# All weight groups from 2 on built on GpSimd, half-row transposes for groups 4 to 8, and the first tile's norm moved: a fused deformable convolution and mixture of experts on eight Trainium2 cores

## The chip, the cores and the metric

The kernel runs on all 8 cores of one Trainium2 chip, each core on one image of the batch of 8. The metric is the device time in microseconds of the slowest core; the median of the runs shown is 58.01 us.

## The reference

What every core computes for its image x (64 channels, 16 by 16 pixels, 256 tokens), cut to what matters:

```python
def bilinear_sample(img, py, px):          # img: 8 channels of one group
    y0, x0 = floor(py), floor(px)
    wy1, wx1 = py - y0, px - x0
    wy0, wx0 = 1 - wy1, 1 - wx1
    return (gather(y0, x0) * wy0 * wx0 + gather(y0, x0 + 1) * wy0 * wx1
            + gather(y0 + 1, x0) * wy1 * wx0 + gather(y0 + 1, x0 + 1) * wy1 * wx1)

v = ln_c(x)                                # norm over channels
off  = conv3x3(v, w_off) + b_off           # 8 groups x 9 taps x (y, x)
attn = softmax(conv3x3(v, w_attn) + b_attn, over the 9 taps)
samp = bilinear_sample(v, base_y + off_y, base_x + off_x)      # 8 groups x 9 taps x 8 channels
x = x + einsum('gnkhw,gkhw,ognk->ohw', samp, attn, w_out) + b_out
t = tokens(x)                              # 256 x 64
y = ln_t(t)
p = softmax(y @ gate_w + gate_b); top 2 of 16 experts, renormalised -> dispatch
hidden = silu(y @ w1[e]) * (y @ w2[e])     # 16 experts, 128 hidden
t = t + sum over e of dispatch[e] * (hidden @ w3[e])
```

All of it is in fp32.

## The kernel before, in words

Tokens lie on the partitions: two tiles of 128 tokens. Each tile has nine units (one per tap of the convolution), 18 in all, taken in pairs as nine **groups** n = 0 to 8; group 4 holds the last unit of tile 0 and the first of tile 1. Sampling is done by matrix product: for each token, group and tap a row of 64 weights over a window of 4 image rows by 16 columns (zero but for four places) is multiplied with the windows of the image; there are five overlapping windows, and the right one is picked afterwards. A group goes through this pipeline, whose order on each engine is written out by hand:

1. **Build.** One instruction multiplies row factors by column factors into `wgt[n % 4]` (`build_weights`, line 286), 128 x 1024 numbers. VectorE builds groups 0, 1, 4 and 6 (0 and 4 in two halves), GpSimd 2, 3, 5, 7 and 8 (`POOL_GROUPS`). The row factors come from VectorE's `row_weights` (line 518), in nine pieces (`WROW_PIECES`); for GpSimd they lie in SBUF, since it can't read PSUM.
2. **Transposes** on TensorE (line 980): eight 128 x 128 ones per group, four per unit, each unit into its own PSUM bank. Unit u waits for its weights and for the evacuation of unit u - 2.
3. **Evacuation** on ScalarE (line 805): two copies of 128 x 512, one per unit, into `wgt_t`.
4. **Products** (line 999): `wgt_t` times the windows, 16 matmuls of 64 weight columns and 80 moving columns, which the profile lists as 32 records. Group n writes banks 4 and 5 or 6 and 7, so it waits for the picks of group n - 2.
5. **Base copy** on ScalarE (`first_window`, line 797), window 0 into `samp`; then four predicated copies on VectorE (`pick`, line 573) overwrite it where a later window is due.

TensorE issues transposes of group n + 1, then products of group n, and so on. Behind products 5 it transposes the samples of tile 0 (`tail_transposes`, line 1013), behind transposes of group 7 the last unit (`tail_last`, line 1023), behind products 6 it multiplies by w_out (`tail_conv`, line 1033). VectorE then adds the residual and normalises (`residual_norm`: lines 583 to 597, with a power on GpSimd, line 382), its last step is y of tile 0; TensorE transposes y between products 7 and 8 (line 1039), ScalarE copies it out (`y_first`, line 821). After products 8 come the gate (line 1045) and the experts in nine steps: `hidden` (line 1063) on TensorE, silu on ScalarE (line 899), `hid` on VectorE (line 688), `expert_out` (line 1078), scaling (lines 701 to 719). Tile 1's tail runs between the first steps of the experts. ScalarE loads the table for silu once, at a dummy activation behind the base copy of group 4 (line 888).

Of the kernel before, what the change touches and what calls it, by code (L numbers as in the profile page):

```python
# [24 lines left out]
P = 128  # L25
B, C, H, W = 8, 64, 16, 16
G, CG, KK = 8, 8, 9
# [27 lines left out]
EVAC_BUFS = 4  # L55

# [7 lines left out]
WROW_PIECES = ((0, 2), (2, 4), (4, 6), (6, 8), (8, 9), (9, 10), (10, 12), (12, 14), (14, 18))  # L64
POOL_GROUPS = (2, 3, 5, 7, 8)
WROW_HOME = (0, 9)
# [30 lines left out]
def block_kernel(nc, x_tokens, w_pos, w_xl, positions, small, w_out, gate, gate_bias, w1, w2, w3, out):  # L97
    with ExitStack() as ctx:
# [55 lines left out]
        wgt_t = [sb(f"wgt_t{i}", [P, PAIRS, P]) for i in range(EVAC_BUFS)]  # L154
# [38 lines left out]
        ROW_BANKS, ROW_COLS = (0, 1), (3 * SAMPLES, 2 * SAMPLES)  # L193
# [8 lines left out]
        LAST_COLS = slice(0, P)  # L202
# [35 lines left out]
        s_base = sem("s_base")  # L238
        s_share = sem("s_share")
# [32 lines left out]
        def row_factors(first, last):  # L272

            if first // 2 in POOL_GROUPS:
                return wrow[:, G * first:G * last, :]
            j = first // KK
            col = ROW_COLS[j] + ROWS * G * (first - WROW_HOME[j])
            return banks[:, ROW_BANKS[j], col:col + ROWS * G * (last - first)].rearrange("p (s r) -> p s r", r=ROWS)
# [49 lines left out]
        def _(pool):  # L328
# [68 lines left out]
            col_distances(1, 2)  # L397
            build(5)
            first_shares()
# [40 lines left out]
        def _(dve):  # L440
# [82 lines left out]
            def soft(j, step):  # L523
# [19 lines left out]
                if step == "ashare":  # L543
                    dve.wait_ge(done, SOFT["arec"])
                    if j == 1:
                        dve.wait_ge(s_wrow, 5)
# [15 lines left out]

            def pick(n):

                dve.wait_ge(s_base, n + 1)
# [198 lines left out]
        def _(act):  # L764
# [35 lines left out]

            def evacuate(u):
# [3 lines left out]
                nc.scalar.activation(wgt_t[u % EVAC_BUFS][:], banks[:, TR_BANK + u % 2, :]  # L805
# [7 lines left out]
            def tail_last(j):  # L813
                act.wait_ge(s_st, 2 * j + 2)
                nc.scalar.activation(samp_t[0:C, j, OSTEPS - 1, :], banks[0:C, OUT_BANKS[j], LAST_COLS],
# [54 lines left out]
            first_window(0)  # L870
# [4 lines left out]
            exponentials(1)  # L875
            for n in range(1, GROUPS):
                if n + 1 < GROUPS:
                    evacuate(2 * n + 2)
# [294 lines left out]
```

## Time and profile before

| | |
|---|---|
| median of 3 runs | 58.01 us (58.0 to 58.13) |
| the profiled execution | 57.98 us |
| its span, slowest core | 56.2 us (cores: 55.4 to 56.2) |
| TensorE busy | 49.7 us (88%) |
| VectorE busy | 42.7 us (76%) |
| ScalarE busy | 29.8 us (53%) |
| GpSimd busy | 24.7 us (44%) |

The span runs from the first to the last instruction of the core; the 1.8 us between it and the time lie outside. PE is TensorE's matmul side, PEld its weight loads, DVE VectorE, ACT ScalarE, POOL GpSimd. Starts are microseconds from the start of the span.

### The profile page before, as it was taken

The page shows a single profiled execution, that of the slowest core. Times are in us where ns is not written, and L with a number is a line of the kernel's source. Part 1 is how long each engine was busy: PE and PEld are TensorE (multiplying, and loading weights), DVE is VectorE, ACT ScalarE, POOL GpSimd, SP SyncE. Part 2 cuts the span into 40 slices and gives each one's busy share as a digit, 9 for nine tenths or more (in the row PEclk, how much of TensorE's full clock was granted, in tenths as well). Part 3 has the DMA queues.
Part 4 walks back from the last instruction along what each step waited for, and adds up shares of the span by engine and source line. Part 5 has one row for each costly group of instructions (what it writes and reads, how often), then busy time and mean ns, then how long its engine had stood idle before and what let it go on. Part 6 is the DMA issues. An engine that isn't in the chain of part 4 may idle for free.

```text
span 56.2 us, 2069 instructions; the slowest of 8 cores (55.4 to 56.2 us)
## 1 busy us (share of the span) xinstructions
PE 49.7 (88%) x808; PEld 42.1 (75%) x808; DVE 42.7 (76%) x152; ACT 29.8 (53%) x68; POOL 24.7 (44%) x41
## 2 busy tenths in 40 slices
PE   2999999977979999999999998999999999799500
PEld 1678599845968888989898986997888988578300
DVE  3844769998999899995726287689978899996860
ACT  0440403899999999974998173148042244213200
POOL 4349002939999287699100030003030784628100
PEclk9999999999999999999999999999999999999985
DMA  0594308999930000000000000000000000010001
GB/s 0 107 121 103 127 0 192 251 210 187 315 96 12 12 0 0 0 0 0 17 0 0 0 12 0 0 0 0 12 0 0 0 12 6 0 23 0 0 6 23
DMA packets 1554, 2.59 MB, mean 46 GB/s; under 512 B 772, under 2 KB 1160, under 8 KB 1416
## 3 DMA queue, kind: packets, MB, share of 16 engines
q1 hardware_dynamic: 1248, 2.07, 15.6%
q10 hardware_dynamic: 296, 0.39, 4.6%
q8 instruction: 6, 0.10, 0.7%
q14 instruction: 4, 0.03, 0.2%
HBM read 2.39 MB, written 0.07 MB: 44 GB/s over the span
## 4 chain that ended last, share of the span: by engine, by line
PE 63%; DVE 18%; ACT 9%; issue 5%; DVEq 0%
PE banks L999 18%; PE banks L980 12%; PE banks L1063 12%; PE banks L915 8%; PE banks L1078 5%; ACT silu L899 3%; PE banks L1033 3%; DVE samp L573 2%; ACT wgt_t L805 2%; PE banks L942 2%; DVE partial L719 1%; DVE hid L688 1%; DVE hrow L494 1%; ACT hcol L840 1%; DVE wcount L486 1%
## 5 line engine op out<-in xcount | busy, mean ns | idle before, releaser
L573 DVE COPY_PREDICATED samp<-beyond,banks 128x128 f32<-128x128 uint32 x36 | 10.7, 301 | 3.5 <-ACT samp L797 2.6
L999 PE MATMUL banks<-win,wgt_t 128*64 128x80 f32 x288 | 11.9, 236 | 0.3 <-ACT wgt_t L805 0.3
L999 PEld LDWEIGHTS banks<-win,wgt_t 128*64 128x64 f32 x288 | 10.5, 137 | 1.9 <-issue 1.2
L980 PE MATMUL banks<-ident,wgt 128*128 128x128 f32 x72 | 10.0, 280 | 0.7 <-DVE wgt L286 0.3
L286 POOL TENSOR_TENSOR wgt<-wrow,hcol 128x1024 f32<-128x1024 f32 x5 | 9.6, 1931 | 2.2 <-DVE banks L518 1.3
L805 ACT ACTIVATE wgt_t<-banks 128x512 f32<-128x512 f32 x18 | 9.8, 588 | 1.2 <-PE banks L980 1.2
L899 ACT ACTIVATE silu<-banks 128x512 f32<-128x512 f32 (+1 forms) x9 | 5.0, 550 | 10.3 <-PE banks L1063 10.3
L1063 PE MATMUL banks<-y_ch,w12s 64*128 64x128 f32 x128 | 9.4, 284 | 0.0
L980 PEld LDWEIGHTS banks<-ident,wgt 128*128 128x128 f32 x72 | 7.7, 141 | 2.0 <-DVE wgt L286 0.8
L1063 PEld LDWEIGHTS banks<-y_ch,w12s 64*128 64x128 f32 x128 | 7.9, 187 | 0.4
L915 PE MATMUL banks<-warm 128*128 128x256 bf16 x30 | 6.3, 381 | 1.1 <-DVE warm L441 1.1
L1078 PE MATMUL banks<-w3s,hid 128*64 128x64 f32 x128 | 5.7, 229 | 1.1 <-DVE hid L688 1.1
L688 DVE TENSOR_TENSOR hid<-silu,banks 128x512 f32<-128x512 f32 (+1 forms) x9 | 5.6, 623 | 1.1 <-ACT silu L899 1.0
L361 POOL TENSOR_TENSOR hcol<-px,cst 128x384 f32<-128x384 f32 (+1 forms) x5 | 4.3, 884 | 4.9 <-DVE px L557 3.9
L1078 PEld LDWEIGHTS banks<-w3s,hid 128*64 128x64 f32 x128 | 4.5, 137 | 2.3 <-DVE hid L688 1.6
L915 PEld LDWEIGHTS banks<-warm 128*128 128x128 bf16 x30 | 3.8, 134 | 2.5 <-DVE warm L441 1.1
L286 DVE TENSOR_TENSOR wgt<-banks,hcol 128x512 f32<-128x512 f32 (+1 forms) x6 | 5.0, 863 | 0.1
L382 POOL TENSOR_TENSOR rstd<-var_eps,minus_half 128x1 f32<-128x1 f32 x2 | 1.1, 550 | 8.9 <-DVE var_eps L593 8.9
L832 ACT ACTIVATE hcol<-hcol 128x384 f32<-128x384 f32 (+2 forms) x6 | 3.1, 520 | 2.6 <-DVE hcol L555 2.6
L407 POOL TENSOR_TENSOR total<-total,scaled 128x256 f32<-128x256 f32 x4 | 2.9, 728 | 3.1 <-DVE scaled L701 3.1
L797 ACT ACTIVATE samp<-banks 128x128 f32<-128x128 f32 x9 | 2.5, 276 | 2.9 <-PE banks L999 2.8
L840 ACT ACTIVATE hcol<-hcol 128x384 f32<-128x384 f32 (+2 forms) x6 | 3.1, 522 | 0.1
(106 smaller groups left out, 62.4 us busy)
## 6 DMA issues: line engine op xcount, KB each, us to landing
w12s<-in_w SPq DMA_DIRECT2D x2, 512.0 KB, 6.6
w3s<-in_w SPq DMA_DIRECT2D x1, 512.0 KB, 9.2
wxl<-in_w_xl ACTq DMA_DIRECT2D x1, 360.0 KB, 5.2
wp<-in_w_pos SPq DMA_DIRECT2D x1, 180.0 KB, 4.0
wo<-in_w_out SPq DMA_DIRECT2D x1, 160.0 KB, 7.3
x_tok<-in_x SPq DMA_DIRECT2D x1, 64.0 KB, 2.0
out_tokens<-result SPq DMA_DIRECT2D x2, 32.0 KB, 1.5
cst<-in_small ACTq DMA_DIRECT2D x1, 20.0 KB, 2.2
```

Source lines behind the costliest of these rows:

```text
L286: return eng.tensor_tensor(wgt[n % WGT_BUFS][:, lo:hi], row_factors(units[0], units[-1] + 1).unsqueeze(3).broadcast_to(shape), hcol[:, s, ...
L361: nc.gpsimd.tensor_tensor(hcol[:, SAMPLES * j + lo:SAMPLES * j + hi, :], px[:, j, lo:hi].unsqueeze(2).broadcast_to(shape), col_no.unsqueez ...
L573: nc.vector.copy_predicated(samp[:, 2 * n:2 * n + 2].rearrange("p u g c -> p (u g) c"), past[:, 2 * G * n:2 * G * (n + 1), v - 1].unsqueez ...
L688: nc.vector.tensor_tensor(hid[q % 2][:, 0:width], silu[q % 2][:, 0:width], banks[:, H2_BANK + q % 2, 0:width], ALU.mult).then_inc(s_hid, 1)
L805: nc.scalar.activation(wgt_t[u % EVAC_BUFS][:], banks[:, TR_BANK + u % 2, :] .rearrange("p (a t) -> p a t", a=PAIRS), ACT.Copy).then_inc(s ...
L840: nc.scalar.activation(cols, cols, ACT.Relu, bias=1.0, scale=-1.0).then_inc(s_hcol, 1)
L899: nc.scalar.activation(silu[q % 2][:, 0:width], banks[:, H1_BANK + q % 2, 0:width], ACT.Silu).then_inc(s_silu, 1)
L915: nc.tensor.matmul(banks[:, MM_BANK, 0:2 * P], warm[:, 0:P], warm[:, 0:2 * P], start=True, stop=True)
L980: last = nc.tensor.transpose(banks[:, TR_BANK + u % 2, P * a:P * (a + 1)], wgt[n % WGT_BUFS][:, g:g + 2].rearrange("p g r w -> p (g r w)") ...
L999: last = nc.tensor.matmul(slots[half, :, 0:CW], wgt_t[u % EVAC_BUFS][:, a, half], win[:, a], start=True, stop=True)
L1063: last = nc.tensor.matmul(banks[:, bank + q % 2, P * i:P * (i + 1)], w12[rows, first + i, :], y_ch[rows, j], start=True, stop=True)
L1078: last = nc.tensor.matmul(banks[half, EO_BANK + q % 2, C * i:C * (i + 1)], hid[q % 2][:, tokens], w3s[:, first + i, :], start=True, stop=True)
```

## The change

- GpSimd builds group 4 and group 6 too, VectorE only 0 and 1; the row factors of units 4 to 8 and 9 to 17 are made in one piece each.
- The base copies of groups 0 to 3 go from ScalarE to VectorE.
- From group 4 on, the eight 128 x 128 transposes of a group become sixteen: the upper and the lower 64 rows (tokens) of each are transposed by an instruction of their own, 64 moving columns each, the two halves into two banks. Both evacuations of a group wait for all sixteen, and the next group's transposes wait for both evacuations.
- y of tile 0 goes ahead of pick 7 and behind pick 6 with its whole chain, its transpose goes behind products 8, the last unit's transpose of tile 0 directly behind the others, the table load for silu behind the base copy of group 7, the softmax of tile 1 ahead of its rows.

```diff
-WROW_PIECES = ((0, 2), (2, 4), (4, 6), (6, 8), (8, 9), (9, 10), (10, 12), (12, 14), (14, 18))
-POOL_GROUPS = (2, 3, 5, 7, 8)
+WROW_PIECES = ((0, 2), (2, 4), (4, 9), (9, 18))
+POOL_GROUPS = (2, 3, 4, 5, 6, 7, 8)
+VECTOR_BASES = 4
+SPLIT_GROUP = 4
...
@@ GpSimd @@
             build(3)
             col_distances(1, 2)
+            build(4)
             build(5)
+            build(6)
             first_shares()
             build(7)
             build(8)
@@ VectorE @@
+            def first_window(n):
+
+                dve.wait_ge(s_mm, 2 * n + 2)
+                bank = MM_BANK + 2 * (n % 2)
+                slots = banks[:, bank:bank + 2, :].rearrange("p u (g x) -> p (u g) x", x=SLOT)
+                nc.vector.tensor_copy(samp[:, 2 * n:2 * n + 2].rearrange("p u g c -> p (u g) c"),
+                                      slots[:, :, 0:CW].rearrange("p s (c v) -> p s c v", v=WINS)[:, :, :, 0]
+                                      ).then_inc(s_base_first, 1)
...
             build(1, group_units(1))
-            row_weights(3)
-            row_weights(4)
+            soft(1, "amax")
+            soft(1, "ash")
             for step in ("beyond", "count", "trow", "drow"):
                 rows("c", step)
-            soft(1, "amax")
-            soft(1, "ash")
-            pick(0)
             for step in ("asum", "arec", "ashare"):
                 soft(1, step)
-            for piece in range(5, len(WROW_PIECES)):
-                row_weights(piece)
-            build(4, (8,))
-            build(4, (9,))
-            pick(1)
-            build(6, group_units(6))
-            pick(2)
-            pick(3)
+            first_window(0)
+            row_weights(3)
+            pick(0)
+            for n in range(1, VECTOR_BASES):
+                first_window(n)
+                pick(n)
             pick(4)
             pick(5)
-            for step in ("x1", "stats", "moments", "eps"):
+            pick(6)
+            for step in ("x1", "stats", "moments", "eps", "y"):
                 residual_norm(0, step)
-            pick(6)
-            residual_norm(0, "y")
             pick(7)
             pick(8)
@@ ScalarE @@
+            def evacuate_group(n):
+
+                act.wait_ge(s_tr, 2 * n + 2)
+                act.wait_ge(s_mm, 2 * n - EVAC_BUFS + 2)
+                first = 2 * (n % 2)
+                for h, tokens in enumerate(HALVES):
+                    nc.scalar.activation(wgt_t[:, first:first + 2, :, tokens], banks[:, TR_BANK + h, :]
+                                         .rearrange("p (u a t) -> p u a t", u=2, a=PAIRS), ACT.Copy).then_inc(s_ev, 1)
...
             for n in range(1, GROUPS):
                 if n + 1 < GROUPS:
-                    evacuate(2 * n + 2)
-                    if n == 6:
-                        tail_last(0)
-                    evacuate(2 * n + 3)
-                first_window(n)
+                    if n + 1 < SPLIT_GROUP:
+                        evacuate(2 * n + 2)
+                        evacuate(2 * n + 3)
+                    else:
+                        evacuate_group(n + 1)
+                if n >= VECTOR_BASES:
+                    first_window(n)
...
-                if n == 4:
-
-                    nc.scalar.activation(silu_warm[:], cst[:, 0:1], ACT.Silu)
                 if n == 5:
                     tail(0)
+                    tail_last(0)
                 if n == 7:
+
+                    nc.scalar.activation(silu_warm[:], cst[:, 0:1], ACT.Silu)
+                if n == 8:
                     y_first(0)
@@ TensorE @@
+            def split_transposes(n):
+
+                pe.wait_ge(s_wgt[n], 1)
+                pe.wait_ge(s_ev, 2 * n)
+                for u in group_units(n):
+                    for a in range(PAIRS):
+                        g = G * (u % 2) + 2 * a
+                        col = C * (PAIRS * (u % 2) + a)
+                        for h, tokens in enumerate(HALVES):
+                            last = nc.tensor.transpose(banks[:, TR_BANK + h, col:col + C],
+                                                       wgt[n % WGT_BUFS][tokens, g:g + 2]
+                                                       .rearrange("p g r w -> p (g r w)"), ident[tokens, tokens])
+                last.then_inc(s_tr, 2)
...
                 for u in group_units(n):
-                    pe.wait_ge(s_ev, u + 1)
+                    pe.wait_ge(s_ev, u + 1 if n < SPLIT_GROUP else 2 * n + 2)
...
             for n in range(GROUPS):
-                if 0 < n < GROUPS - 1:
+                if 0 < n < SPLIT_GROUP - 1:
                     transposes(2 * n + 2)
                     transposes(2 * n + 3)
-                if n == 6:
-                    tail_last(0)
+                elif SPLIT_GROUP - 1 <= n < GROUPS - 1:
+                    split_transposes(n + 1)
                 window_products(n)
...
                 if n == 5:
                     tail_transposes(0)
+                    tail_last(0)
                 if n == 6:
                     tail_conv(0)
-                if n == 7:
+                if n == 8:
                     y_transpose(0)
```

How the order of the instructions moves, at three places. TensorE from the products of group 3 to the gate, before (L980 are the transposes, L999 the products, L1013 and L1023 the transposes of the samples, L1033 the product with w_out, L1039 y):

```order
L999 MATMUL banks<-win,wgt_t 64x2x40 x16
L980 MATMUL banks<-ident,wgt 128x128 x8
L999 MATMUL banks<-win,wgt_t 64x2x40 x16
L1013 MATMUL banks<-ident,samp 128x128 x4
L980 MATMUL banks<-ident,wgt 128x128 x8
L1023 MATMUL banks<-ident,samp 64x128
L999 MATMUL banks<-win,wgt_t 64x2x40 x16
L1033 MATMUL banks<-wo,samp_t 64x64 x10
L980 MATMUL banks<-ident,wgt 128x128 x8
L999 MATMUL banks<-win,wgt_t 64x2x40 x16
L1039 MATMUL banks<-ident,y_tok 128x128
L999 MATMUL banks<-win,wgt_t 64x2x40 x16
```

and of the change (L1013 are now the half-row transposes, L1032 the products, L1046 and L1055 the samples, L1065 w_out, L1071 y, L1077 the gate):

```order
L1032 MATMUL banks<-win,wgt_t 64x2x40 x16
L1013 MATMUL banks<-ident,wgt 128x64 x16
L1032 MATMUL banks<-win,wgt_t 64x2x40 x16
L1046 MATMUL banks<-ident,samp 128x128 x4
L1055 MATMUL banks<-ident,samp 64x128
L1013 MATMUL banks<-ident,wgt 128x64 x16
L1032 MATMUL banks<-win,wgt_t 64x2x40 x16
L1065 MATMUL banks<-wo,samp_t 64x64 x10
L1013 MATMUL banks<-ident,wgt 128x64 x16
L1032 MATMUL banks<-win,wgt_t 64x2x40 x32
L1071 MATMUL banks<-ident,y_tok 128x128
L1077 MATMUL banks<-gw,y_ch 128x16
```

Sixteen transposes of 64 columns stand where eight of 128 stood, and y's transpose stands behind both last groups of products.

ScalarE at the end of the groups, of the change (L816 evacuations, L806 base copies, L828 and L833 the samples of tile 0, L910 the table load and its dummy, L839 y, L919 silu):

```order
L816 ACTIVATE wgt_t<-banks 128x8x64 x2
L806 ACTIVATE samp<-banks 128x128
L828 ACTIVATE samp_t<-banks 128x512
L833 ACTIVATE samp_t<-banks 64x128
L816 ACTIVATE wgt_t<-banks 128x8x64 x2
L806 ACTIVATE samp<-banks 128x128
L816 ACTIVATE wgt_t<-banks 128x8x64 x2
L806 ACTIVATE samp<-banks 128x128
L910 ACT_TABLE_LOAD
L910 ACTIVATE silu_warm<-cst 128x1
L806 ACTIVATE samp<-banks 128x128
L839 ACTIVATE y_ch<-banks 128x128
```

The table load, which stood behind the base copy of group 4, now stands between the base copies of groups 7 and 8, ahead of y.

## Rows read from the trace of the kernel before

**Rows 1.** Span and mean granted TensorE clock of the core profiled.

```profile
core 7: 56.2 us, clock 1.000
```

**Rows 2.** Chain that ended last, from transposes 5: start us, us, what.

```profile
23.77 1.02 PE banks L980 x8
24.80 1.33 PE banks L999 x32
26.12 1.03 PE banks L980 x8
...
29.98 1.26 PE banks L999 x32
31.23 0.60 PE banks L1033 x20
```

**Rows 3.** Stage of the groups: busy time of PE, PEld, DVE, ACT, POOL, granted clock.

```profile
16.70:36.00 19.30, 19.07 (x340) 16.79 (x340) 14.43 (x50) 14.86 (x36) 8.54 (x7) 1.00 0.02 4
```

**Rows 4.** The chain in the experts: hidden (L1063) and expert_out (L1078).

```profile
40.31 1.09 PE banks L1063 x16
41.40 0.61 PE banks L1078 x16
```

**Rows 5.** Weight loads by form (rows*columns): count | busy us, mean ns of one | idle.

```profile
L1063 PEld LDWEIGHTS banks<-y_ch,w12s 64*128 64x128 f32 x128 | 7.9, 188 | 0.4
L980 PEld LDWEIGHTS banks<-ident,wgt 128*128 128x128 f32 x72 | 7.7, 141 | 2.0 <-DVE wgt L286 0.8 <-issue 0.5
L1078 PEld LDWEIGHTS banks<-w3s,hid 128*64 128x64 f32 x128 | 4.5, 137 | 2.3 <-DVE hid L688 1.6
```

**Rows 6.** Timeline of PEld from 23.69 to 23.80: start us, us busy, count.

```profile
23.70 0.20 PEld L980 LDWEIGHTS banks<-ident,wgt 128*128 128x128 f32 x2
```

**Rows 7.** Timeline of TensorE: start us, us busy, what, count.

```profile
21.39 1.10 PE L980 MATMUL banks<-ident,wgt 128*128 128x128 f32 x8
...
35.80 0.39 PE L1045 MATMUL banks<-gw,y_ch 64*128 64x16 f32 x2
36.03 2.05 PE L1063 MATMUL banks<-y_ch,w12s 64*128 64x128 f32 x32
...
38.01 0.66 PE L1013 MATMUL banks<-ident,samp 128*128 128x128 f32 x4
...
38.70 0.69 PE L1078 MATMUL banks<-w3s,hid 128*64 128x64 f32 x16
...
40.24 1.16 PE L1063 MATMUL banks<-y_ch,w12s 64*128 64x128 f32 x16
```

**Rows 8.** Evacuations on ScalarE, and the chain where TensorE waits for one.

```profile
20.47 1.07 ACT L805 ACTIVATE wgt_t<-banks 128x512 f32<-128x512 f32 x2
...
16.61 0.14 issue
16.75 1.12 PE banks L980 x8
```

**Rows 9.** Timeline of ScalarE at its table load, idle time and releaser in brackets.

```profile
26.17 0.28 ACT L797 ACTIVATE samp<-banks 128x128 f32<-128x128 f32 x1 [0.69 <-PE banks L999]
26.46 1.28 ACT L888 ACT_TABLE_LOAD   x1
...
27.87 1.06 ACT L805 ACTIVATE wgt_t<-banks 128x512 f32<-128x512 f32 x2
```

**Rows 10.** Timeline of VectorE and GpSimd: a build, picks, and the norm's chain.

```profile
19.86 1.93 POOL L286 TENSOR_TENSOR wgt<-wrow,hcol 128x1024 f32<-128x1024 f32 x1 [1.29 <-DVE banks L518]
...
31.86 0.23 DVE L583 TENSOR_TENSOR x<-banks,x_tok 128x64 f32<-128x64 f32 x1 [1.41 <-PE banks L1033]
...
32.67 1.31 DVE L573 COPY_PREDICATED samp<-beyond,banks 128x128 f32<-128x128 uint32 x4
...
32.84 0.55 POOL L382 TENSOR_TENSOR rstd<-var_eps,minus_half 128x1 f32<-128x1 f32 x1 [6.00 <-DVE var_eps L593]
33.89 0.34 DVE L597 TENSOR_SCALAR y_tok<-x,moments,rstd 128x128 f32<-128x128 f32 x1
```

More of the change, by code:

```diff
@@ L153, in block_kernel @@
         wgt = [sb(f"wgt{i}", [P, 2 * G, ROWS, W]) for i in range(WGT_BUFS)]
-        wgt_t = [sb(f"wgt_t{i}", [P, PAIRS, P]) for i in range(EVAC_BUFS)]
+        wgt_t = sb("wgt_t", [P, EVAC_BUFS, PAIRS, P])
         samp = sb("samp", [P, UNITS, G, CG])
@@ L192, in block_kernel @@
         TROW_COLS = slice(SAMPLES, 2 * SAMPLES)
-        ROW_BANKS, ROW_COLS = (0, 1), (3 * SAMPLES, 2 * SAMPLES)
+        ROW_BANK, ROW_COL = 0, 3 * SAMPLES
         EXP_COLS = (slice(4 * SAMPLES, 5 * SAMPLES), slice(5 * SAMPLES, 6 * SAMPLES))
@@ L201, in block_kernel @@
         H1_BANK, H2_BANK, EO_BANK = 2, 6, 4
-        LAST_COLS = slice(0, P)
+        LAST_BANK, LAST_COLS = 1, slice(0, P)
         OUT_COLS = slice(P, P + C)
@@ L238, in block_kernel @@
         s_base = sem("s_base")
+        s_base_first = sem("s_base_first")
         s_share = sem("s_share")
@@ L275, in row_factors @@
                 return wrow[:, G * first:G * last, :]
-            j = first // KK
-            col = ROW_COLS[j] + ROWS * G * (first - WROW_HOME[j])
-            return banks[:, ROW_BANKS[j], col:col + ROWS * G * (last - first)].rearrange("p (s r) -> p s r", r=ROWS)
+            col = ROW_COL + ROWS * G * first
+            return banks[:, ROW_BANK, col:col + ROWS * G * (last - first)].rearrange("p (s r) -> p s r", r=ROWS)
         def build_weights(eng, n, units):
@@ L545, in soft @@
                     if j == 1:
-                        dve.wait_ge(s_wrow, 5)
+                        dve.wait_ge(s_wrow, 3)
                     nc.vector.tensor_tensor(ashare, aexp[j], arec[:, j].unsqueeze(1).broadcast_to([P, KK, G]),
@@ L561, in build @@
                 build_weights(nc.vector, n, units).then_inc(s_wgt[n], 1)
+            def first_window(n):
[5 more added lines that the diff above has]
+                                      ).then_inc(s_base_first, 1)
             def pick(n):
-                dve.wait_ge(s_base, n + 1)
+                if n < VECTOR_BASES:
+                    dve.wait_ge(s_base_first, n + 1)
+                else:
+                    dve.wait_ge(s_base, n + 1 - VECTOR_BASES)
                 bank = MM_BANK + 2 * (n % 2)
@@ L869, in _ @@
             abs_columns(1, 0)
-            first_window(0)
+            exponentials(1)
             evacuate(2)
@@ L971, in transposes @@
                 n = u // 2
-                pe.wait_ge(s_wgt[n], 2 if u in (1, 9) else 1)
+                pe.wait_ge(s_wgt[n], 2 if u == 1 else 1)
                 if u == 0:
@@ L998, in window_products @@
                         for half in HALVES:
-                            last = nc.tensor.matmul(slots[half, :, 0:CW], wgt_t[u % EVAC_BUFS][:, a, half], win[:, a],
+                            last = nc.tensor.matmul(slots[half, :, 0:CW], wgt_t[:, u % EVAC_BUFS, a, half], win[:, a],
                                                     start=True, stop=True)
@@ L1017, in tail_last @@
             def tail_last(j):
-                if OUT_BANKS[j] == TAIL_BANK:
-                    pe.wait_ge(s_se, 2 * j + 1)
-                else:
-                    pe.wait_ge(s_tr, UNITS)
+                if j == 0:
+                    pe.wait_ge(s_wrow, len(WROW_PIECES))
                 u = KK * (j + 1) - 1
-                nc.tensor.transpose(banks[0:C, OUT_BANKS[j], LAST_COLS],
+                nc.tensor.transpose(banks[0:C, LAST_BANK, LAST_COLS],
                                     samp[:, u].rearrange("p g c -> p (g c)"), ident[:]).then_inc(s_st, 1)
```

7 lines of the change are left out of this document (3 added, 4 removed).

## The prediction

> **What bounds the kernel now.** I read the spans of the cores first: the core profiled takes 56.2 us at full clock [rows 1], and the execution it belongs to took 57.98 us, 0.03 below the median of 58.01; the sum below is made against 57.98. What a measurement here can tell from no change is about 0.3%, 0.17 us. The chain of waits comes next. Between 16.7 and 36 us it stays on TensorE almost without a break: transposes 1.02 or 1.03 us, products 1.26, and again [rows 2]. The stage by itself says the same: TensorE busy 19.07 of 19.30 us at clock 1.00, VectorE 14.43, ScalarE 14.86, GpSimd 8.54 [rows 3]. So a group costs 1.03 + 1.26 = 2.29 us of TensorE. One group in these rows shows 1.33 for its products, so 2.35 from 23.77 to 26.12: there VectorE's picks were late by a few hundredths. Hence the two things to ask of the change: what it takes from TensorE's 2.29 us, and which loop is the longest once it has.
>
> **The half-row transposes.** Eight transposes of 128 rows, 128 columns become sixteen of 64 rows, 64 columns. No row shows that form. The new transposes have the 64 moving columns of the first and the 64 by 128 weights of the second. What decides is thus whether a load of 64 x 128 weights holds up the next pair. For the experts' hidden products such a load lasts 188 ns; a transpose's 128 x 128 load lasts only 141, as long as the 137 of a 128 x 64 load of expert_out [rows 5]. And at 23.70 two transpose loads together are busy for 0.20 us, so the second began 0.06 us behind the first [rows 6]. A load of transposes over 128 columns therefore fits into the 0.06 us that a pair of 64 columns needs. I take 0.61 us for a group's sixteen transposes (0.69 until the last has ended [rows 7]), with 1.09 (1.16 [rows 7]) as the upper end; the lower end is 0.51, half of 1.03.
>
> The Trainium skill, "TensorE: Matmul & The Clock Gate", section "LDWEIGHTS (loading the stationary operand)", says that a load takes its columns divided by 1.2 in ns whatever its rows, some 107 ns for 128. By it sixteen half-row loads in eight pairs would take 8 x 0.107 = 0.86 us and with the change of form about 1.0, which is an estimate from that page, and the change would leave transposes at their 1.03. The trace disagrees for transposes [rows 6] and fits it for the hidden products; this is the first rival below.
>
> **The new loop.** TensorE alone would now need 0.61 + 1.26 = 1.87 us per group. But the transposes of a group now wait for both evacuations of the group before, and these for all its transposes: 0.69 transposing, 0.05 to ScalarE (products that start at 24.80 and last 1.33 [rows 2] release it at 26.17 [rows 9]), 1.08 for the two evacuations (1.07 [rows 8], 1.06 [rows 9], and 512 numbers written in runs of 64 should cost the same), 0.14 back to TensorE [rows 8]. That is 1.96 us, longer than 1.87: this loop is the bound where groups follow each other directly. It saves 2.29 - 1.96 = 0.33 per group, not the 0.42 of the transposes.
>
> **The stage step by step**, starts in us:
> - Transposes 4 start at 21.39 now [rows 7]. They must now wait for both evacuations of group 3, which end at 20.47 + 1.07 = 21.54 [rows 8], less up to 0.28 since ScalarE no longer makes base copy 1 ahead of them (a base copy is 0.28 [rows 9]). I take 21.5 with the hand-over, 0.1 later than now.
> - Transposes 5 at 23.46, 6 at 25.42 (two loops). Products 5 at 26.03, end 27.29.
> - The samples of tile 0, four transposes and one, cost 0.69 (from 38.01 to 38.70 in tile 1's tail [rows 7]): transposes 7 at 27.98, products 6 at 28.59.
> - Products 6 and w_out take 1.26 + 0.60 as now [rows 2]: transposes 8 at 30.45, products 7 at 31.06. Products 8 wait for the evacuations: 30.45 + 1.96 = 32.41, and the next form can start at 33.67.
> - y's transpose then takes 0.33, hand-over 0.05, copy 0.28, hand-over 0.05: the gate could start at 34.38. But ScalarE meets the table load first. Products 7 end at 31.06 + 1.33 = 32.39, base copy 7 starts at 32.44, and from the start of a base copy through load and dummy to the next copy it is 27.87 - 26.17 = 1.70 [rows 9]. Base copy 8 thus starts at 34.14, y's copy some 0.2 behind it (an estimate, 0.28 less a small overlap of the two), ends at 34.65, and the gate starts at 34.70 instead of 35.80 [rows 7]. The moved load costs 0.32 there; before, it lay under a wait of ScalarE.
>
> **Sum: 34.70 - 35.80 = -1.10 us.** Behind the gate nothing is changed on any engine, so all of it should reach the end: 57.98 - 1.10 = 56.88.
>
> **What I cost at nothing, and its cover.** GpSimd's two further builds at 1.93 us: it has 8.54 busy of 19.30 [rows 3]. Its builds of tile 1 begin now at 19.86, after waiting 1.29 for row factors [rows 10]; these now come ahead of pick 0 (1.31 us of VectorE), so build 4 can start at some 18.9, an estimate from 19.86 less most of that. Builds then end at 20.8, 22.8, 24.7 and, behind the shares' 0.4, 27.0 and 28.9, against uses at 21.5, 23.5, 25.4, 28.0 and 30.5: ahead by 0.6 at the least. If the start stayed at 19.86, group 4 would be late by 0.3. VectorE loses two builds of as many numbers as GpSimd's and gains four base copies of about 0.28 each: it gets freer, and the late pick that cost 0.06 goes. Products 8 need pick 6: products 6 end at 29.92, base copy and hand-overs 0.36, picks 1.31 [rows 10], 31.6, under 32.41. The norm of tile 0 now stands behind pick 6: from the residual at 31.86 to the power's end at 33.39 it is 1.53, y 0.34 and hand-overs 0.04 [rows 10], so y ends at 33.5, just under 33.67. Pick 7 follows until 34.8, and the first hidden products need it; they come 0.23 behind the gate [rows 7], at 34.93. This cover is thin: what y loses beyond 0.1 us shows in the time.
>
> **Rivals.**
> - *The half-row transposes cost 1.09.* Either a 64 x 128 load takes for transposes what it takes for the hidden products (188 ns, [rows 5]), or the halves don't run side by side. Then the loop is 1.16 + 0.05 + 1.08 + 0.14 = 2.43, longer than today's 2.29, because evacuation no longer overlaps transposing. Transposes 5 start at 23.93, 6 at 26.36, 7 at 29.40, 8 at 32.35, products 8 at 34.78, the gate at 37.1: +1.3, 59.2 us. It decides from 0.83 us per group on (1.10 / 5 above 0.61), about 0.09 us between pairs. For it: the only 64 x 128 loads in the trace are slow. Against it: transpose loads are quick where columns are the same 128. It is the rule of the page named above. Chance 0.12.
> - *The hand-over is shorter.* If TensorE takes up transposes 0.06 us behind ScalarE, the loop is 1.88, TensorE again the bound, some 0.08 less in each of four places: 56.5 us. Against it: 0.14 [rows 8]. Chance 0.09.
> - *GpSimd or VectorE becomes the bound in part*: builds above 2.2 us or from 19.86 on, or y and pick 7 late by 0.3 to 0.5. Then 57.2 to 57.4. Builds beside picks show 1.93 without spread, so chance 0.05.
> - *The gain is cancelled*: groups shorter, but the serial loop, table load and late pick together return it, with transposes at some 0.8: 57.9. Chance 0.03.
>
> **The numbers.** The forecast itself has 0.71; the likeliest time is 56.9, own range 56.6 to 57.2. Faster by over 0.3%: 0.71 + 0.09 + 0.05 = 0.85; within: 0.03; slower: 0.12. For 8 in 10 the range takes in the shorter hand-over and the partial bound, from 56.4 to 57.5; it leaves out the slow transposes.
>
> **What would show it.** In the changed profile sixteen transposes take 0.6 us and their loads come in pairs 0.06 us apart; transposes 4 to 5 and 5 to 6 lie 1.96 apart with TensorE waiting for ScalarE each time; ScalarE loads its table between base copies 7 and 8, and TensorE idles about 0.7 us between y and the gate; GpSimd is never waited for. The forecast is wrong if the transposes take over 0.8 us, if the loop is set by another engine, or if what follows the gate changes in length.

## The result, and the profile after

The changed kernel takes 57.14 us (median of 4 runs, 57.02 to 58.01) where the kernel before takes 58.07 beside it (58.00 to 58.18): a ratio of 0.9823, interval 0.9801 to 0.9845. Timed once more later (`after_again` below) it took 57.05 (5 runs), ratio 0.9822, interval 0.9805 to 0.9840. The forecast was 56.9. Medians here and in the table below are of all executions, while ratios and intervals are of the fast ones alone, so the execution of 58.01, over 1.5% above the fastest, counts in the median only.

The slowest core's span went from 56.2 to 54.9, by 1.3 us, but the profiled execution's time only from 57.98 to 57.02, by 0.96. So the execution spends 2.1 us outside that span instead of 1.8. Inside the span the change did a little more than forecast; outside it something was lost for which I had no term.

First the chain of waits of the changed kernel through the groups (start us, us, what; it answers to [rows 2]). L1013 are half-row transposes, L1032 products, L1065 w_out, L806 and L839 copies on ScalarE, L910 the table load:

```profile
20.03 1.27 PE banks L1032 x32
21.29 0.67 PE banks L1013 x16
21.96 1.26 PE banks L1032 x32
23.22 0.01 issue
23.23 0.71 PE banks L1013 x16
23.94 1.26 PE banks L1032 x32
...
28.52 1.26 PE banks L1032 x32
29.78 0.58 PE banks L1065 x20
30.36 0.64 PE banks L1013 x16
31.00 1.28 PE banks L1032 x32
32.28 0.02 issue
32.30 0.28 ACT samp L806
32.58 0.02 issue
32.60 1.28 ACT L910
33.88 0.01 issue
33.89 0.20 ACT silu_warm L910
34.10 0.17 ACT samp L806
34.26 0.18 ACT y_ch L839
```

The reader is to see two things. Sixteen transposes take 0.67 to 0.71 us and a run of products 1.26, and it is 1.98 us from one group's transposes to the next (21.25, 23.23, 25.21 below), where [rows 2] have 1.03 + 1.26 = 2.29. And the chain leaves TensorE at 32.28, for base copy 7, the table load, its dummy, base copy 8 and y's copy: 2.2 us of ScalarE in a row.

The timeline of TensorE and ScalarE around it (start us, us busy, what; idle time and releaser in brackets; it answers to [rows 7, 8, 9]):

```profile
20.04 1.07 ACT L823 ACTIVATE wgt_t<-banks 128x512 f32<-128x512 f32 x2
...
21.25 0.71 PE L1013 MATMUL banks<-ident,wgt 64*128 64x64 f32 x16
...
23.23 0.71 PE L1013 MATMUL banks<-ident,wgt 64*128 64x64 f32 x16
...
25.21 0.71 PE L1013 MATMUL banks<-ident,wgt 64*128 64x64 f32 x16
25.96 1.09 ACT L816 ACTIVATE wgt_t<-banks 128x512 f32<-128x512 f32 x2 [0.43 <-PE banks L1013]
...
30.29 0.71 PE L1013 MATMUL banks<-ident,wgt 64*128 64x64 f32 x16
30.93 2.67 PE L1032 MATMUL banks<-win,wgt_t 128*64 128x80 f32 x64
...
33.53 0.33 PE L1071 MATMUL banks<-ident,y_tok 128*128 128x128 f32 x1
...
34.48 0.39 PE L1077 MATMUL banks<-gw,y_ch 64*128 64x16 f32 x2 [0.62 <-ACT y_ch L839]
34.72 2.05 PE L1095 MATMUL banks<-y_ch,w12s 64*128 64x128 f32 x32
```

The gate starts at 34.48 instead of 35.80 [rows 7]. Such starts hold noise of the first microseconds: copies of the normalised image begin at 5.84 here and at 5.97 in the kernel before. I therefore measure **the stage** from VectorE's first comparison of sampling positions (tile `beyond`, at 7.43 before, 7.30 after) to the gate. It is 28.35 to 28.38 us on seven of the eight cores of the kernel before (28.53 on core 2, whose chain starts with a weight transfer, `wxl`, that lands at 7.02), and 27.16 to 27.20 on all eight of the changed one: **1.19 us shorter**. From the gate to the issue of the output's last transfer it is 18.50 to 18.53 before and 18.39 to 18.40 after.

### The profile page after: what moved, and what is told of

It reads as the page before. It is cut to its first block, busy times and chain, and to the rows that moved or that the text cites. A ratio compares the mean times of both kernels' runs of the same rounds, so it can differ in the third digit from the quotient of the medians.

```text
span 54.9 us, 2128 instructions; the slowest of 8 cores (54.5 to 54.9 us)
## 1 busy us (share of the span) xinstructions
PE 47.8 (87%) x848; PEld 40.8 (74%) x848; DVE 41.1 (75%) x148; ACT 29.1 (53%) x64; POOL 28.4 (52%) x43
## 3 DMA queue, kind: packets, MB, share of 16 engines
q1 hardware_dynamic: 1248, 2.07, 15.8%
## 4 chain that ended last, share of the span: by engine, by line
PE 62%; DVE 14%; ACT 13%; issue 5%; DVEq 0%
PE banks L1032 19%; PE banks L1095 12%; PE banks L935 8%; PE banks L1013 6%; PE banks L1000 5%; PE banks L1110 5%; ACT silu L919 3%; PE banks L1065 3%; ACT L910 2%; ACT wgt_t L823 2%; PE banks L962 2%; DVE partial L728 2%; DVE hid L697 1%; PE banks L1077 1%; DVE hrow L497 1%
## 5 line engine op out<-in xcount | busy, mean ns | idle before, releaser
L287 POOL TENSOR_TENSOR wgt<-wrow,hcol 128x1024 f32<-128x1024 f32 x7 | 13.3, 1931 | 0.4 <-DVE wrow L521 0.4
L1032 PE MATMUL banks<-win,wgt_t 128*64 128x80 f32 x288 | 11.9, 236 | 0.3 <-ACT wgt_t L823 0.3
L1032 PEld LDWEIGHTS banks<-win,wgt_t 128*64 128x64 f32 x288 | 10.6, 137 | 1.4 <-issue 0.7
L919 ACT ACTIVATE silu<-banks 128x512 f32<-128x512 f32 (+1 forms) x9 | 5.0, 550 | 10.7 <-PE banks L1095 10.7
L816 ACT ACTIVATE wgt_t<-banks 128x512 f32<-128x512 f32 x10 | 5.4, 594 | 2.3 <-PE banks L1013 2.3
L1000 PE MATMUL banks<-ident,wgt 128*128 128x128 f32 x32 | 4.6, 281 | 0.7 <-DVE wgt L287 0.4
L1000 PEld LDWEIGHTS banks<-ident,wgt 128*128 128x128 f32 x32 | 3.4, 140 | 1.6 <-DVE wgt L287 0.8
L850 ACT ACTIVATE hcol<-hcol 128x384 f32<-128x384 f32 (+2 forms) x6 | 3.1, 520 | 2.6 <-DVE hcol L558 2.6
L1013 PE MATMUL banks<-ident,wgt 64*128 64x64 f32 x80 | 3.6, 228 | 0.0
L1013 PEld LDWEIGHTS banks<-ident,wgt 64*128 64x128 f32 x80 | 3.0, 138 | 0.6 <-issue 0.2
```

The lines of the kernel that those rows point to most:

```text
L287: return eng.tensor_tensor(wgt[n % WGT_BUFS][:, lo:hi], row_factors(units[0], units[-1] + 1).unsqueeze(3).broadcast_to(shape), hcol[:, s, ...
L816: nc.scalar.activation(wgt_t[:, first:first + 2, :, tokens], banks[:, TR_BANK + h, :] .rearrange("p (u a t) -> p u a t", u=2, a=PAIRS), AC ...
L919: nc.scalar.activation(silu[q % 2][:, 0:width], banks[:, H1_BANK + q % 2, 0:width], ACT.Silu).then_inc(s_silu, 1)
L1000: last = nc.tensor.transpose(banks[:, TR_BANK + u % 2, P * a:P * (a + 1)], wgt[n % WGT_BUFS][:, g:g + 2].rearrange("p g r w -> p (g r w)") ...
L1013: last = nc.tensor.transpose(banks[:, TR_BANK + h, col:col + C], wgt[n % WGT_BUFS][tokens, g:g + 2] .rearrange("p g r w -> p (g r w)"), id ...
L1032: last = nc.tensor.matmul(slots[half, :, 0:CW], wgt_t[:, u % EVAC_BUFS, a, half], win[:, a], start=True, stop=True)
```

## The experiments

All medians, ratios and ranges are in this table. "Stage" and "gate to output" are as above, on the profiled execution; spans and time less span are those of all executions. `full_rows`, `serial_halves`, `vector_builds` and `rows_alone` shared one chip, `vector_builds_psum`, `y_copy_first`, `unit_banks_y` and `long_program` a second, and `after_again`, `wide_warm`, `narrow_warm` and `bases_on_act` a third; each has the kernel before beside it.

| kernel | stage | gate to output | slowest core's span | time less span | median | ratio [interval] |
|---|---|---|---|---|---|---|
| before (all chips) | 28.36 | 18.51 | 56.2-56.7 | 1.73-1.85 | 58.0-58.2 | 1 |
| changed, first time | 27.18 | 18.40 | 54.9-55.1 | 2.03-3.11 | 57.14 | 0.9823 [0.9801, 0.9845] |
| full_rows | 28.73 | 18.38 | 56.4-56.8 | 1.94-2.11 | 58.66 | 1.0082 [1.0053, 1.0110] |
| serial_halves | 28.60-28.81 | 18.38 | 56.4-56.7 | 2.10-3.38 | 59.57 | 1.0264 [1.0216, 1.0311] |
| vector_builds | 30.13-30.22 | 18.39 | 58.3-58.6 | 1.74-3.12 | 60.71 | 1.0430 [1.0337, 1.0522] |
| rows_alone | 28.97 | 18.51 | 56.8-57.2 | 2.24-3.18 | 59.88 | 1.0244 [1.0157, 1.0330] |
| vector_builds_psum | 28.72 | 18.40 | 56.4-56.7 | 2.07-2.82 | 59.23 | 1.018 by the medians |
| y_copy_first | 27.01 | 18.57 | 54.8-55.4 | 2.60-3.52 | 58.20 | 0.9986 [0.9956, 1.0016] |
| unit_banks_y | 26.84 | 18.57 | 54.7-55.0 | 2.75-3.48 | 57.96 | 0.9975 [0.9947, 1.0004] |
| long_program | 28.36-29.26 | 18.52 | 56.5-57.4 | 1.74-3.05 | 58.84 | 1.0049 [1.0010, 1.0088] |
| after_again | 27.18 | 18.39 | 54.9-55.0 | 2.03-2.20 | 57.05 | 0.9822 [0.9805, 0.9840] |
| wide_warm | 27.17 | 18.40 | 55.0-55.2 | 2.49-3.39 | 58.19 | 1.0023 [1.0000, 1.0046] |
| narrow_warm | 27.16-27.78 | 18.40 | 55.2-56.1 | 1.94-2.17 | 57.24 | 0.9860 [0.9836, 0.9885] |
| bases_on_act | 27.64 | 18.40 | 55.3-55.6 | 2.13-2.51 | 57.80 | 0.9950 [0.9934, 0.9966] |

### full_rows: the change without the half-row transposes

```diff
-SPLIT_GROUP = 4
+SPLIT_GROUP = 9
```

> The changed kernel with full 128-row transposes and one evacuation per unit in every group; all else of the change stays. Theory (the half-row transposes carry the gain, 0.61 us instead of 1.03 per group): transposes again 1.03 us, period of a group 2.29 us instead of 1.98, and the table load and the norm of tile 0 behind the last products are now dearer because nothing is saved ahead of them: 58.4 to 58.9 us, so slower than the kernel before (58.07). Rival (the gain comes from unloading VectorE and ScalarE, the transposes only ride along): 57.3 to 57.7 us.

The time, 58.66, is as the theory had it. Stage 28.73, 1.55 longer than in the changed kernel and 0.37 longer than in the kernel before. Groups follow each other every 2.28 us again. So without the half rows all the rest of the change is a small loss: the table load behind base copy 7 keeps the gate waiting while TensorE has gained nothing. Its gate (the timeline of TensorE):

```profile
36.32 0.39 PE L1077 MATMUL banks<-gw,y_ch 64*128 64x16 f32 x2 [0.86 <-ACT y_ch L839]
```

### rows_alone: the kernel before with the half-row transposes only

The transposes and the evacuation of groups 4 to 8 are as in the change, and the last unit of tile 0 is transposed ahead of transposes 7, as there; builds, base copies, table load and norm stay as before. The edit against the kernel before, cut:

```diff
+SPLIT_GROUP = 4
...
-                    evacuate(2 * n + 2)
                     if n == 6:
                         tail_last(0)
-                    evacuate(2 * n + 3)
+                    if n + 1 < SPLIT_GROUP:
+                        evacuate(2 * n + 2)
+                        evacuate(2 * n + 3)
+                    else:
+                        evacuate_group(n + 1)
```

> The kernel before with nothing but the half-row transposes and the group-wise evacuation from group 4 on: builds, base copies, table load and the norm stay as they were. Theory (the rest of the change is what lets them pay): picks of VectorE and the table load of ScalarE behind group 4 now stand in the loop, 58.4 to 58.9 us, not faster than before. Rival (half-row transposes pay by themselves): 56.9 to 57.4 us.

Stage 28.97, 0.6 longer than before. The half rows alone lose as well. The time, 59.88, lies 1 us above the range expected: the span grew by 0.6, and 2.24 to 3.18 us lie outside it. Three things stand in the way. From 19.9 to 24.8 the chain is VectorE's builds and picks, and products 4 wait for a pick. ScalarE has the table load in the middle of the groups, and now, since the loop runs through ScalarE, it is no longer under a wait. And the norm comes late. Timelines of TensorE and ScalarE:

```profile
24.80 1.33 PE L1025 MATMUL banks<-win,wgt_t 128*64 128x80 f32 x32 [0.21 <-DVE samp L574]
...
26.47 1.28 ACT L901 ACT_TABLE_LOAD   x1
...
27.88 1.07 ACT L808 ACTIVATE wgt_t<-banks 128x512 f32<-128x512 f32 x2
...
29.65 0.30 PE L1049 MATMUL banks<-ident,samp 128*64 128x128 f32 x1 [1.03 <-ACT samp_t L820]
...
34.90 0.33 PE L1065 MATMUL banks<-ident,y_tok 128*128 128x128 f32 x1 [0.57 <-DVE y_tok L598]
```

The two halves of the change are worth +0.37 and +0.61 us of stage alone and -1.18 together. The half rows take TensorE out of the way, and the other edits clear the engines that then set the pace. No run moves the table load, the norm or the softmax of tile 1 by itself, so what each of these moves is worth is not shown.

### serial_halves: the same half-row transposes, not in pairs

```diff
-                for u in group_units(n):
-                    for a in range(PAIRS):
...
-                        for h, tokens in enumerate(HALVES):
+                for h, tokens in enumerate(HALVES):
+                    for u in group_units(n):
+                        for a in range(PAIRS):
```

> The changed kernel with the sixteen half-row transposes of a group in another order: eight of the lower rows, then eight of the upper, so that neighbours share their half of the array. Theory (two halves run side by side): 16 x 0.058 instead of 8 x 0.058 us, transposes 1.1 us, the loop 2.4 us instead of 1.98: 58.9 to 59.4 us. Rival (an instruction costs its 64 columns whatever its neighbour): no change, 57.0 to 57.3 us.

Eight transposes of the lower 64 rows now follow each other, then eight of the upper. The timeline of TensorE:

```profile
21.50 0.99 PE L1013 MATMUL banks<-ident,wgt 64*128 64x64 f32 x16
22.42 1.33 PE L1032 MATMUL banks<-win,wgt_t 128*64 128x80 f32 x32
23.76 0.99 PE L1013 MATMUL banks<-ident,wgt 64*128 64x64 f32 x16
```

Until the products start it is 0.92 us for sixteen, against 0.64 in pairs (23.23 to 23.87). Five groups at 0.28 more are 1.4 us, and the stage is 1.42 longer on six of the eight cores (1.6 on the other two, where the chain starts with the `wxl` transfer, as on core 2 of the kernel before). So the gain needs the two halves side by side. I had expected 1.1 for the sixteen and a loop of 2.4; it is 0.99 until the last ends, and 2.26 from 21.50 to 23.76. It is 0.92 / 16 = 0.058 us each with nothing beside them. The time scatters from 58.50 to 59.88 at spans of 56.4 to 56.7, since 2.10 to 3.38 us lie outside the span. By the rule of the Trainium skill weighed in the prediction ("TensorE: Matmul & The Clock Gate", section "LDWEIGHTS (loading the stationary operand)") sixteen such loads in a row would take 16 x 0.107 = 1.7 us, an estimate from that page; the measurement decides against it for these transposes. The prediction also said that this rule fits the hidden products; a pair of them takes 1.09 / 8 = 0.136 us [rows 4] where the rule has 0.107, so it comes nearer there but does not fit.

### vector_builds and vector_builds_psum: groups 4 and 6 built on VectorE

```diff
@@ GpSimd @@
-            build(4)
             build(5)
-            build(6)
...
@@ VectorE @@
             pick(0)
-            for n in range(1, VECTOR_BASES):
-                first_window(n)
-                pick(n)
+            build(4, group_units(4))
+            first_window(1)
+            pick(1)
+            build(6, group_units(6))
+            first_window(2)
...
```

The first reads row factors in SBUF, as GpSimd needs them; the second in PSUM, as the kernel before did. For that it also has

```diff
-WROW_PIECES = ((0, 2), (2, 4), (4, 9), (9, 18))
-POOL_GROUPS = (2, 3, 4, 5, 6, 7, 8)
+WROW_PIECES = ((0, 2), (2, 4), (4, 8), (8, 9), (9, 10), (10, 12), (12, 14), (14, 18))
+POOL_GROUPS = (2, 3, 5, 7, 8)
```

> The changed kernel with VectorE building groups 4 and 6 again (in one instruction each, behind pick 0 and pick 1), all else as changed. Theory (half-row transposes need a VectorE that isn't a build behind): picks come late, products 3 to 5 wait for them, 58.2 to 58.7 us. Rival (VectorE has enough slack): 57.0 to 57.3 us.

> The changed kernel with VectorE building groups 4 and 6, their row factors in PSUM as in the kernel before (in the run before this one VectorE read them from SBUF, its build took 2.10 us instead of 1.23 and GpSimd's instructions beside it grew from 0.41 to 1.39 and from 1.93 to 2.4). Theory (half-row transposes need a VectorE free of builds): builds of 1.2 us, two more pieces of row factors and their order make picks 1 to 3 late, core span 56.4 to 56.8 us, time 58.3 to 59.0. Rival (only the SBUF reading hurt): core span 54.8 to 55.3, time 57.1 to 57.5.

The second has its span, 56.4 to 56.7, where it was expected (the median of 59.23 lies 0.2 above the range). Its stage is 28.72: from 18.8 to 25.6 the chain is VectorE's builds, base copies and picks, and products 4 start when pick 2 ends. The two builds and the finer pieces of row factors that they bring (eight pieces instead of four) cost 1.54 us of stage, and this is what building on GpSimd spares. The first, expected at 58.2 to 58.7, took 60.71; its stage is 1.4 us longer still. The timeline of vector_builds, VectorE and GpSimd:

```profile
19.30 1.94 POOL L287 TENSOR_TENSOR wgt<-wrow,hcol 128x1024 f32<-128x1024 f32 x1 [0.36 <-DVE wrow L519]
20.22 2.10 DVE L287 TENSOR_TENSOR wgt<-wrow,hcol 128x1024 f32<-128x1024 f32 x1
21.20 1.39 POOL L376 TENSOR_TENSOR samp<-samp,arec 128x128 f32<-128x128 f32 x1
...
22.73 4.79 POOL L287 TENSOR_TENSOR wgt<-wrow,hcol 128x1024 f32<-128x1024 f32 x2
23.78 1.96 DVE L287 TENSOR_TENSOR wgt<-wrow,hcol 128x1024 f32<-128x1024 f32 x1
```

VectorE's build takes 2.10 and 1.96 us instead of 1.23. Its ends, 22.32 and 25.74, lie each 1.08 behind the end of the GpSimd build that ran when it began (21.24; 22.73 + 1.93 = 24.66). GpSimd in turn needs 1.39 for the shares (0.41 in the changed kernel) and 4.79 for two builds (3.81). Both read as one engine waiting for the other to finish. This is what the Trainium skill says, "SBUF — State Buffer", section "Who interferes with whom": a VectorE instruction with both inputs in SBUF takes the port that GpSimd reads through, and the other waits for the whole of it. The trace agrees, with these numbers; with one input in PSUM (vector_builds_psum) VectorE's builds are 1.23 and GpSimd's two 3.81 again.

### bases_on_act: the four base copies back on ScalarE

```diff
-VECTOR_BASES = 4
+VECTOR_BASES = 0
```

> The changed kernel with the first four base copies back on ScalarE (the part of the change that moved them to VectorE undone, all else kept). Theory: ScalarE gets four copies of about 0.3 us back ahead of base copy 7; its evacuations of groups 4 and 5 and base copies 5 and 6 come later, the table load and base copies 7 and 8 with them, and the gate of the last form products of tile 0 to the experts opens 0.3 to 0.6 later: span 55.2 to 55.6 against 54.9. Rival (ScalarE's queue has room for them, since it waits for PSUM filled by TensorE anyway): span 54.8 to 55.0, the same as the changed kernel beside it.

Stage 27.64, 0.46 longer, and a span of 55.3 to 55.6, as the theory had it. The evacuation of group 4 is where it shows: it starts at 22.62 instead of 22.00 (0.49 later when the 0.13 by which this core's stage begins later is taken off), since base copies stand ahead of it on ScalarE, and transposes 5 wait for it (timelines of ScalarE and TensorE):

```profile
22.62 1.06 ACT L813 ACTIVATE wgt_t<-banks 128x512 f32<-128x512 f32 x2
...
23.83 0.71 PE L1011 MATMUL banks<-ident,wgt 64*128 64x64 f32 x16 [0.32 <-ACT wgt_t L813]
```

### y_copy_first and unit_banks_y: what binds next

The first copies y ahead of base copy 8. The second also gives each unit's eight transposes their own two banks in groups 4 to 6, so that evacuation begins after eight transposes (these further lines are left out here):

```diff
+                if n == 8:
+                    y_first(0)
...
-                if n == 8:
-                    y_first(0)
```

> The changed kernel with ScalarE's copy of y ahead of base copy 8 instead of behind it. Theory (behind the table load ScalarE's two copies in a row set the gate): the gate starts 0.16 us earlier, the end comes 0.08 to 0.16 earlier, core span 54.75 to 54.85. Rival (pick 8 is as urgent as y): no change or up to 0.1 later.

> The changed kernel, with y's copy first, and groups 4 to 6 transposed and evacuated unit by unit again in half rows: the second unit of a group goes to banks 0 and 1, which are free until the samples of tile 0. Theory (the loop of transposes, both evacuations and transposes is the bound where groups follow each other): transposes 5 and 6 come 1.88 to 1.90 us behind 4 and 5 instead of 1.98, TensorE itself is the bound, core span 54.5 to 54.65. Rival (TensorE and the loop are about even, or ScalarE's copies in another order cost what is won): 54.75 to 54.95.

In unit_banks_y transposes 5 and 6 come 1.90 us behind 4 and 5, as the theory had it, and TensorE has no gap:

```profile
21.71 0.71 PE L1029 MATMUL banks<-ident,wgt 64*128 64x64 f32 x16
...
23.61 0.71 PE L1029 MATMUL banks<-ident,wgt 64*128 64x64 f32 x16
...
25.51 0.71 PE L1029 MATMUL banks<-ident,wgt 64*128 64x64 f32 x16
```

So in the changed kernel the loop through ScalarE was the bound, by 0.08 us a group over what TensorE needs alone.

The gate came 0.17 us earlier by the stage, and in unit_banks_y 0.34. Both lost 0.17 behind it (18.57 against 18.40), so that the spans missed the ranges of the theory, 54.8 to 55.4 and 54.7 to 55.0. The timeline of y_copy_first shows why:

```profile
33.52 2.60 DVE L588 COPY_PREDICATED samp<-beyond,banks 128x128 f32<-128x128 uint32 x8
...
34.67 0.39 PE L1077 MATMUL banks<-gw,y_ch 64*128 64x16 f32 x2 [0.46 <-ACT y_ch L839]
...
35.07 2.06 PE L1095 MATMUL banks<-y_ch,w12s 64*128 64x128 f32 x32
```

Hidden products start 0.40 behind the gate instead of 0.24. They need pick 7, which is the first half of the eight and ends at 33.52 + 1.31 = 34.83, 0.24 ahead of them; in the changed kernel the eight start at 33.16, pick 7 ends at 34.47, and the hidden products come 0.25 behind it. So y and pick 7 bind together there. It is the cover that the prediction called thin. This is argued from these rows; no run moved pick 7 alone. Half of unit_banks_y's gain is left inside the span, 0.17, and neither is a better kernel by its time: 2.60 to 3.52 us lie outside the span, 0.5 to 1.4 more than in the changed kernel (which was not timed on their chip).

### after_again, long_program, wide_warm, narrow_warm: the time outside the span

In all 52 executions of the kernel before on the three chips, time less the slowest core's span is 1.73 to 1.85. In the changed kernel it was 2.03 to 2.12 three times and 3.11 once, and in its variants up to 3.5. The half-row transposes lengthen TensorE's program from 808 to 848 matmuls. long_program is the kernel before with the first twenty warm-ups of 256 columns as sixty of 85 (40 instructions more); narrow_warm does the same in the changed kernel, wide_warm makes them ten of 512 (10 fewer); after_again is the changed kernel itself.

```diff
-            keep_warm(WARM[0])
+            for _ in range(3 * WARM[0]):
+                nc.tensor.matmul(banks[:, MM_BANK, 0:85], warm[:, 0:P], warm[:, 0:85], start=True, stop=True)
```

> The kernel before, its 20 warm-up matmuls of 256 columns made 60 of 85: as much TensorE time, 80 records more, like the 40 further transposes of the change. Its output is the same. The change took 1.3 us off the core's span but 0.9 off the time: time less span went from 1.8 to 2.1 us, and above 2.1 in some executions of kernels with half-row transposes. Theory (what lies outside the span grows with the length of TensorE's program): span 56.2 as before, time less span 2.0 or more. Rival (it comes from the half-row instructions or from what else changed): 1.8, time 58.0 to 58.2.

> The changed kernel itself, timed once more on the chip of the next three kernels. Theory A (what is lost outside the slowest core's span grows with the length of TensorE's program, and varies from execution to execution): spans 54.8 to 55.2, time less span between 2.0 and 3.5, so a median of 57.0 to 58.3, against 1.73 to 1.85 in every execution of the kernel before. Rival B (the 2.1 us of the first measurement is this kernel's own constant): time less span 2.0 to 2.2 in all executions, median 57.1, ratio 0.982. Rival C (the variation belongs to the chips of the later experiments, not to the kernels): then the kernel before varies on this chip too.

> The changed kernel with the first twenty warm-up matmuls of 256 columns made ten of 512: ten matmuls fewer in TensorE's program, the same columns. The span should stay at 54.8 to 55.2 (the warm-ups end ahead of the transposes of the normalised rows as before; the memset of the 512 columns is some 0.15 us longer). Theory A (length of the program): time less span is smaller than in the changed kernel, 1.8 to 2.0, median near 56.9. Rival (another property of the change, such as the order or the half-row operands): time less span as in the changed kernel timed beside it.

> The changed kernel with the first twenty warm-up matmuls of 256 columns made sixty of 85: forty matmuls more in TensorE's program, the same columns. Theory A: time less span larger than in the changed kernel beside it, 2.6 to 3.6, median 57.6 to 58.6 with a span of 54.8 to 55.6. Rival (not the length): time less span as in the changed kernel beside it.

long_program had seemed to speak for the length of the program: 1.74 to 3.05 outside (its spans grew too, 56.5 to 57.4). Then wide_warm, shorter than the changed kernel, lost the most (2.49 to 3.39 in 12 runs, median 3.2), and narrow_warm, the longest of all, was as the changed kernel (1.94 to 2.17). **The theory of the length falls.** What holds is that the loss comes with the kernel and not with the chip, though in some kernels it varies from execution to execution (1.74 to 3.12 in vector_builds): on the third chip after_again stays at 2.03 to 2.20, the kernel before at 1.75 to 1.85, and wide_warm beside them lies 1 us higher, with a stage of 27.17 that is the same. y_copy_first exchanges two instructions of ScalarE and has as much outside its span, on another chip. What in the program sets it I could not find: the trace shows nothing ahead of a core's first instruction or behind its last, and time less span also holds whatever time cores start apart. It stays open.

## Why the prediction was right, and where it missed

- *Half-row transposes, 0.61 us taken, 0.51 to 1.09 as ends.* Measured 0.64 until the products start, 0.71 until the last ends (0.69 expected). The length of the loads was rightly read from [rows 5, 6]: 138 ns, not the 188 of the hidden products:

```profile
L1013 PE MATMUL banks<-ident,wgt 64*128 64x64 f32 x80 | 3.6, 228 | 0.0
L1013 PEld LDWEIGHTS banks<-ident,wgt 64*128 64x128 f32 x80 | 3.0, 138 | 0.6 <-issue 0.2
```

  These are the groups of the changed kernel by form (count | busy us, mean ns of one | idle). serial_halves bears out the reason, that pairs run side by side. The first rival is out (59.2 us as printed; 57.98 + 1.3 is 59.3).
- *The loop through ScalarE, 1.96 us.* Measured 1.98 twice (21.25, 23.23, 25.21), from 0.71, 0.04, 1.09 and 0.14. The shorter hand-over is out: transposes 6 start 0.14 behind the evacuation that ends at 23.98 + 1.09 = 25.07, and in bases_on_act, where TensorE stands idle for it, it is again 0.14 in the chain (from 23.69 to 23.83). unit_banks_y shows that this loop was the bound. One observation in the list of what would show it was wrong: TensorE does not wait visibly each time, since its own 0.64 + 1.33 fill the loop but for 0.01.
- *The stage step by step.* In the kernel before's clock (0.13 added) transposes 4, 5, 6, 7 and 8 start at 21.38, 23.36, 25.34, 27.93 and 30.42; forecast 21.5, 23.46, 25.42, 27.98 and 30.45. The first was 0.12 too late because I took off too little for the base copy that ScalarE loses: 21.54 and the hand-over of 0.14 are 21.68, and 21.5 takes off only 0.18 of the 0.28 named. The evacuation of group 3 ends at 20.04 + 1.07 + 0.13 = 21.24, 0.30 earlier than before, and transposes 4 start 0.14 behind it. The rest lost this lead again at 0.02 or 0.03 a group. y's transpose is at 33.66, forecast 33.67.
- *The table load.* Base copy 7 to base copy 8 is 1.70 us (32.30 to 34.00), as taken from [rows 9]; y's copy follows 0.16 later, its end comes 0.27 after that. Forecast were 0.2 and some 0.31, so the gate came at 34.61 by the same clock instead of 34.70: -1.19, not -1.10. TensorE waits 0.62 there, forecast about 0.7.
- *GpSimd, costed at nothing.* In the kernel before's clock the builds start at 19.02 (18.9 estimated from [rows 10]) and end at 24.73 and 28.87 (24.7 and 28.9 forecast); TensorE never waits for GpSimd. The timeline of GpSimd:

```profile
18.89 5.71 POOL L287 TENSOR_TENSOR wgt<-wrow,hcol 128x1024 f32<-128x1024 f32 x3 [0.35 <-DVE wrow L521]
...
24.93 3.81 POOL L287 TENSOR_TENSOR wgt<-wrow,hcol 128x1024 f32<-128x1024 f32 x2
```

- *"Behind the gate nothing is changed on any engine, so all of it should reach the end."* **This is the step that missed.** Inside the span it held, and 0.11 came on top (VectorE starts `partial`, 17 us behind the gate, 0.11 earlier, though nothing was changed there; the cause is open). The time did not follow the span: 1.78 us outside in the kernel before became 2.12. The sum was made against 57.98 as if what lies around the span were fixed. The kernel before had given no reason for doubt, and even the kernels here give no rule for it; but a step that is not shown to be constant needs a bound. With 1.19 + 0.11 for the stage and what follows, 0.13 for the earlier start, and 0.13 given back between the last transfer's issue and the end (54.31 to 56.2, 52.88 to 54.9), the span of core 7 is 1.3 shorter; less 0.34 outside, 0.96. (On core 1 the stage begins at 7.43 and 7.44 and it is 1.89 from that issue to the end both times, so there the 1.3 are 1.19 + 0.11 alone.)

The forecast of 56.9 was thus 0.15 to 0.25 below the medians, within its own range of 56.6 to 57.2, because a gain 0.2 larger and a loss of 0.34 partly cancel. That the loss was only 0.34 is luck: nothing in the prediction bounds it, and wide_warm, with the same stage and 2.49 to 3.39 us outside its span, took 58.19.

## What to carry to other kernels

When a change makes one engine faster, look up the loop that closes through the next one and clear that engine in the same change: here each half of the change lost 0.4 to 0.6 us of stage alone, and together they gained 1.2. Compare stages from a fixed event to a fixed event (here they agree to 0.04 us between most cores) and not by starts or medians alone, and look at time less span before believing either: by the stage unit_banks_y was the best kernel, by the time it was no better than the one before. A build that two engines can do belongs where its operands don't meet the other's: with row factors in SBUF a build on VectorE took 0.7 to 0.9 us more, and GpSimd's instruction beside it 1 us more.

## What the runs showed of the hardware that I had not expected

- Time less span depends on the kernel and lies anywhere from 1.73 to 3.52 us (1.73 to 1.85 in one, 2.49 to 3.39 in another whose stages are the same as those of a third with 2.03 to 2.20), and it did not grow with the number of TensorE's instructions.
- In both kernels with sixty warm-ups TensorE stops once in the middle of a group's products, on core 0, with no semaphore behind it: 0.35 us in narrow_warm (its stage there is 27.78, 0.6 longer than on the others) and 0.64 in long_program (29.26, 0.9 longer), behind the 29th of 32 records in both. No other kernel's chain shows such a stop in the stage on any core. That TensorE lacked instructions there is a guess; no run shows it:

```profile
13.89 1.22 PE banks L1033 x29
15.12 0.35 issue
15.47 0.35 PE banks L1033 x3
```

